# One pipeline of 64 slots through two cross-attention layers and into the first MLP

**Profiler page.** How to read it: one execution, slowest core, us unless ns; L and a number is a source line. 1 busy time by engine, 2 the same in 40 slices (tenths; PEclk the granted TensorE clock), 3 DMA queues, 4 the chain that set the end, 5 groups by cost and what they waited for, 6 DMA issues and landing times. The chain is left out here.

```text
span 1484.5 us, 28453 instructions
## 1 busy us (share of the span) xinstructions
PE 1415.8 (95%) x11575; PEld 1267.4 (85%) x11575; DVE 895.1 (60%) x1929; ACT 626.4 (42%) x1053; POOL 340.5 (23%) x322
## 2 busy tenths in 40 slices
PE   4999999999999899999999999997998989997898
PEld 3899999999998679999999999985887888887787
DVE  6566756666666656666757666664513477776322
ACT  4534334343433543434334343443423346665521
POOL 4201101101001111101101101021753035554654
PEclk8999999999999989999999999997999999998899
DMA  5000000000000000000000000000000000001000
GB/s 173 30 29 2 29 20 11 30 1 30 29 1 30 1 29 2 29 30 1 29 11 20 30 1 30 29 1 3 25 0 8 1 1 1 0 0 61 4 29 28
DMA packets 28984, 30.26 MB, mean 20 GB/s; under 512 B 651, under 2 KB 28883, under 8 KB 28883
## 3 DMA queue, kind: packets, MB, share of 16 engines
q1 hardware_dynamic: 28658, 28.72, 6.0%
q10 hardware_dynamic: 226, 0.10, 0.0%
HBM read 26.72 MB, written 2.10 MB: 19 GB/s over the span
## 5 line engine op out<-in xcount | busy, mean ns | idle before, releaser
L296 POOL TENSOR_TENSOR WLO<-W,WHI 128x512 fp32r<-128x512 f32 x68 | 85.1, 1283 | 770.3 <-DVE WHI L623 770.3
L168 PE MATMUL bank<-SRC_HI,WHI 128*128 128x512 f32 (+1 forms) x576 | 230.3, 400 | 4.0 <-PEq L256 4.0
L169 PE MATMUL bank<-SRC_LO,WHI 128*128 128x512 f32 (+1 forms) x576 | 229.3, 398 | 0.0
L170 PE MATMUL bank<-SRC_HI,WLO 128*128 128x512 f32 (+1 forms) x576 | 229.0, 398 | 0.0
L570 DVE STREAM_TRANSPOSE PRT<-PR 32x256 f32<-32x256 f32 x512 | 223.4, 436 | 8.4
L591 DVE TENSOR_TENSOR CLO<-bank,CHI 128x512 fp32r<-128x512 f32 x128 | 88.1, 691 | 141.7 <-ACT CHI L502 141.5
L478 ACT ACTIVATE QT<-bank,PB 128x512 f32<-128x512 f32 x128 | 88.3, 690 | 189.6 <-PE bank L170 189.5
L168 PE MATMUL bank<-WHI,CHI 128*128 128x256 f32 x512 | 154.6, 302 | 0.0
L168 PE MATMUL bank<-WHI,SRC_HI 128*128 128x256 f32 x512 | 149.4, 292 | 0.0
L170 PE MATMUL bank<-WHI,CLO 128*128 128x256 f32 x512 | 145.1, 283 | 0.0
L169 PE MATMUL bank<-WLO,CHI 128*128 128x256 f32 x512 | 145.1, 283 | 0.0
(11 more groups left out here) (182 smaller groups left out, 2973.4 us busy)
## 6 DMA issues: line engine op xcount, KB each, us to landing
W<-in_wall SPq DMA_DIRECT2D x18, 1024.0 KB, 5.5
V<-in_ctx SPq DMA_DIRECT2D x4, 512.0 KB, 5.3
X<-in_x SPq DMA_DIRECT2D x4, 512.0 KB, 6.4
mlp_w<-in_w SPq DMA_DIRECT2D x2, 1024.0 KB, 8.8
out<-X SPq DMA_DIRECT2D x4, 512.0 KB, 2.9
W<-in_qw SPq DMA_DIRECT2D x1, 256.0 KB, 4.0
W<-in_kw SPq DMA_DIRECT2D x1, 256.0 KB, 4.2
W<-in_vw SPq DMA_DIRECT2D x1, 256.0 KB, 5.0
```

The costliest lines, as they stand in the source:

```text
L168: e.matmul(dst, a_hi, b_hi, start=start, stop=False, **kw)
L169: e.matmul(dst, a_hi, b_lo, start=False, stop=False, **kw)
L170: return e.matmul(dst, a_lo, b_hi, start=False, stop=stop, **kw)
L296: i = e.tensor_tensor(WLO[a][:, j, :, :], W[a][:, j, :, :], WHI[a][:, j, :, :].bitcast(F32), ALU.subtract)
```

**Starting point.**

| | before |
|---|---|
| median of 3 runs | 1488.25 us (1487.54 to 1488.77) |
| the profiled execution | 1486.25 us, its span 1484.5 us |
| mean granted TensorE clock | 0.976 |
| TensorE busy | 1415.8 us, 95% |
| VectorE busy | 895.1 us, 60% |
| ScalarE busy | 626.4 us, 42% |
| GpSimd busy | 340.5 us, 23% |

**Reference program.**

```python
def _cross_attention(q_in, kv_in, wq, bq, wk, bk, wv, bv, wo, bo, bias_k, bias_v):
    qh = (q_in @ wq + bq).reshape(b, q_len, H, K)
    kh = (kv_in @ wk + bk).reshape(b, t, H, K)
    vh = (kv_in @ wv + bv).reshape(b, t, H, K)
    kh = jnp.concatenate([kh, jnp.broadcast_to(bias_k, (b, 1, H, K))], axis=1)
    vh = jnp.concatenate([vh, jnp.broadcast_to(bias_v, (b, 1, H, K))], axis=1)
    logits = jnp.einsum('bqhk,bthk->bhqt', qh, kh) / scale
    weights = jax.nn.softmax(logits, axis=-1)
    ctx = jnp.einsum('bhqt,bthk->bqhk', weights, vh).reshape(b, q_len, H * K)
    return ctx @ wo + bo
...
x = x + _cross_attention(_layer_norm(x, ...), xf_1, ...)
x = x + _cross_attention(_layer_norm(x, ...), xf_2, ...)
h = _layer_norm(x, ln_mlp_scale, ln_mlp_offset)
x = x + jax.nn.gelu(h @ w_fc1 + b_fc1, approximate=False) @ w_fc2 + b_fc2
```

**Patch.** Both layers become one loop of 64 slots; slot n has the front half of unit n and the back half of unit n-1, across the layer boundary too. The statistics and the normalization of group g for layer k come at fixed slots near the end of the layer before, one group in a slot. In a slot the keys come first, then the queries, and the values go to the banks of the keys. The MLP moves into the same block, written out in 32 steps; its first four up-projections stand between the last scores and the last back half. The context is given already turned and is loaded, rounded and split in pieces of 512 tokens without TensorE. The first weight set is loaded in three parts. The bias differences are made once for all heads and no longer by GpSimd for each pair.

```diff
-            def slots(e, L, slot):
-                slot(L, L * UNITS, 0, L * HP, None, False)
...
+            def stats_at(n):
+                if 0 <= n <= 1:
+                    return 0, n + 2
+                for k in range(1, NL + 1):
+                    if 0 <= n - (k * UNITS - 2) < (G if k < NL else 3):
+                        return k, n - (k * UNITS - 2)
+                return None
+            def apply_at(n):
+                if 0 <= n <= 2:
+                    return 0, n + 1
+                for k in range(1, NL + 1):
+                    if 0 <= n - (k * UNITS - 1) < (G if k < NL else 2):
+                        return k, n - (k * UNITS - 1)
+                return None
# sync: the loads
+                    w0 = wall[0].rearrange("j (c p) n -> p j c n", p=P)
+                    ctx_load(0)
+                    e.dma_start(W[0][:, 1:3, :, :], w0[:, 1:3, :, :]).then_inc(w_first, 16)
+                    x_load(0)
+                    e.dma_start(W[0][:, 0, :, :], w0[:, 0, :, :]).then_inc(w_second, 16)
+                    ctx_load(1)
+                    x_load(1)
+                    e.dma_start(W[0][:, 3, :, :], w0[:, 3, :, :]).then_inc(w_in[0], 16)
+                    for g in (2, 3):
+                        x_load(g)
+                        e.wait_ge(ctx_lo, g - 1)
+                        ctx_load(g)
# tensor: start and slots
-                    for g in range(G):
-                        e.wait_ge(ctx_in_g[g], 16)
...
-                        for c in range(DC):
-                            for p in range(GT):
-                                i = e.transpose(CB[g % 2][c][:, p * P:(p + 1) * P], cin[g % 2][:, p, c * P:(c + 1) * P],
-                                                ident[:, :])
+                    e.wait_ge(ctx_lo, 1)
+                    e.wait_ge(w0_lo, 1)
+                    keys(0)
+                    values(0, 0)
+                    values(0, 1)
+                    norm_turn(e, norm, 0, 0, TB)
+                    e.wait_ge(w0_lo, 2)
+                    e.wait_ge(norm.lo, DC)
+                    queries(0)
+                    e.wait_ge(q_out, 2)
+                    norm_turn(e, norm, 0, 1, PROJ)
+                    bias_sums(0)
+                    scores(0)
+                    for n in range(1, SLOTS):
...
+                        keys(n)
...
+                        e.wait_ge(norm.lo, (n // UNITS * G + min(n % UNITS, G - 1) + 1) * DC)
+                        queries(n)
+                        values(n, 0)
+                        if bias is not None:
+                            e.wait_ge(q_out, 2 * n + 2)
+                            bias_turns(*bias, PROJ, n - 1)
+                        weighted(n - 1)
+                        values(n, 1)
+                        if turned_now is not None:
...
+                            norm_turn(e, norm, *turned_now, PROJ)
+                        if g == 0:
+                            bias_sums(n)
+                        scores(n)
+                        output(n - 1)
...
+                    e.wait_ge(w_split, NL * HP + 1)
+                    for q in range(4):
+                        up(q)
+                    e.wait_ge(sub_done, SLOTS)
+                    bias_turns(NL - 1, G - 1, (TB[1], None), SLOTS - 1)
+                    weighted(SLOTS - 1)
+                    e.wait_ge(ptb_out, NL * G)
+                    norm_turn(e, norm, NL, 1, TB)
+                    output(SLOTS - 1)
...
+                    for q in range(4, MQ + 4):
+                        if q < MQ:
+                            up(q)
...
+                        down(q - 4)
# vector: a slot
+                    for n in range(1, SLOTS):
...
+                        softmax(n - 1)
...
+                        if now is not None:
+                            norm_rstd(e, norm, *now)
+                            norm_apply(e, norm, *now)
+                        if took is not None:
...
+                            norm_stats(e, norm, *took)
+                        weighted_rest(n - 1)
+                        if g == 2 and pair + 1 < NL * HP + 1:
+                            round_set(pair + 1, 1 - a)
...
+                        shifted(n)
+                        settle(n - 1)
# host
-        "ctx": given("ctx_2048").reshape(TOK, D),
+        "ctx": given("ctx_2048").reshape(TOK, DC, P).transpose(2, 1, 0),
```

More of the change, by code:

```diff
@@ L231, in program @@
             bw_turned, bw_out, ptb_turned, ptb_out = sem("bw_turned"), sem("bw_out"), sem("ptb_turned"), sem("ptb_out")
[L233 to L239, removed]
-                return None
-            def slots(e, L, slot):
-                slot(L, L * UNITS, 0, L * HP, None, False)
[L248 to L254, removed]
+            LAG, NB = 4, 4
@@ new lines, in program @@
+            MQ = G * FC
+            b2b = sb("m0b2b", [P, D], scope=ph)
+            gh, gl = sb("m0gh", [P, 2, 512], F32R, scope=ph), sb("m0gl", [P, 2, 512], F32R, scope=ph)
+            GH = gh[:, 0, :], gh[:, 1, :], CHI[:, 0, :], CHI[:, 1, :]
+            GL = gl[:, 0, :], gl[:, 1, :], CLO[:, 0, :], CLO[:, 1, :]
+            GF = [V[0][:, 0:2, :], V[0][:, 2:4, :], QT[:, 0, :], QT[:, 1, :]]
+            GF = [t.rearrange("p t n -> p (t n)") if j < 2 else t for j, t in enumerate(GF)]
+            TB = logits[:, 0, :], logits[:, 1, :]
@@ new lines, in bias_at, with scale_chunk @@
+            def bias_at(n):
+                if n >= 1 and (n - 1) // G % HP == HP - 1:
+                    return (n - 1) // UNITS, (n - 1) % G
+                return None
+            def scale_chunk(e, k, g, c, banks):
+                q = (k * G + g) * DC + c
+                prm = norm_prm(k)
+                e.wait_ge(norm.turned, q + 1)
+                if q >= DC:
+                    e.wait_ge(norm.lo, q - 1)
+                e.activation(HT[:, c, :], banks[c][:, :], ACT.Identity, scale=prm[:, c:c + 1],
+                             bias=prm[:, 2 + c:3 + c]).then_inc(norm.full, 1)
+                e.activation(SRC_HI[:, 1, c, g * GTOK:(g + 1) * GTOK], banks[c][:, :], ACT.Identity,
+                             scale=prm[:, c:c + 1], bias=prm[:, 2 + c:3 + c]).then_inc(norm.scaled, 1)
@@ new lines, in _ @@
+                    e.dma_start(b2b[:, :], b_fc2.partition_broadcast(P)).then_inc(b2_in, 16)
+                    e.wait_ge(ctx_lo, 4)
+                    load(1, 1)
+                    for m in range(2, SETS):
+                        e.wait_ge(w_split, m - 1)
+                        e.wait_ge(bw_done, m - 1)
+                        load(m, m % 2)
+                    e.wait_ge(w_split, SETS - 1)
+                    for j, w in enumerate((qw, kw, vw)):
+                        e.dma_start(W[0][:, j, :, :], w.rearrange("(c p) n -> p c n", p=P)).then_inc(wr_in, 16)
@@ L306, in _ @@
[L306 to L314, removed]
+                        i.then_inc(w_split, 1)
@@ new lines, in _ @@
+                    e.wait_ge(w0_hi, 2)
+                    e.tensor_tensor(WLO[0][:, 0, :, :], W[0][:, 0, :, :], WHI[0][:, 0, :, :].bitcast(F32),
+                                    ALU.subtract).then_inc(w0_lo, 1)
+                    norm_lo(e, norm, 0, 0)
+                    e.wait_ge(w_hi, 1)
+                    e.tensor_tensor(WLO[0][:, 3, :, :], W[0][:, 3, :, :], WHI[0][:, 3, :, :].bitcast(F32),
+                                    ALU.subtract).then_inc(w_split, 1)
+                    for n in range(SLOTS + 1):
+                        pair, a, g = unit(n)
+                        if n < SLOTS and g == 2 and pair + 1 < NL * HP + 1:
+                            split(pair + 1, 1 - a)
+                        if apply_at(n) is not None:
+                            norm_lo(e, norm, *apply_at(n))
@@ new lines, in queries @@
+                    def queries(n):
+                        pair, a, g = unit(n)
+                        toks = slice(g * GTOK, (g + 1) * GTOK)
+                        for h in range(2):
+                            if n >= 1:
+                                e.wait_ge(q_out, 2 * n - 1 + h)
+                            else:
+                                e.wait_ge(v_out, h + 1)
+                            for c in range(DC):
+                                i = three(e, PROJ[h][:, :], WHI[a][:, 0, c, h * K:(h + 1) * K],
+                                          WLO[a][:, 0, c, h * K:(h + 1) * K], SRC_HI[:, 1, c, toks],
+                                          SRC_LO[:, 1, c, toks], c == 0, c == DC - 1)
+                            i.then_inc(q_done, 1)
@@ new lines, in values @@
+                    def values(n, j):
+                        pair, a, g = unit(n)
+                        into = PROJ[2 + j] if n else PROJ[j]
+                        if n:
+                            e.wait_ge(k_out, 2 * n + j + 1)
+                        for p in range(2):
+                            t = g * GT + 2 * j + p
+                            for c in range(DC):
```

(200 more changed lines are left out.)

567 lines of the change are left out of this document (253 added, 314 removed).

**Outcome.** Change in run time: -2.9%.

The changed kernel takes 1445.11 us (median of 4 runs, 1444.7 to 1445.79) against 1487.89 us for the kernel before in the same comparison (1486.84 to 1488.77): a ratio of 0.9712, 95% interval 0.97 to 0.9725, about 43 us less. The profiled execution's span is 1442.9 us.

The account below looks back on a forecast made before the run. TensorE, without idle time at full clock inside a layer, was taken as the bound, so gains lie at its breaks: 12 + 37 - 5 = 44 us off, so 1444 us, 8 in 10 between 1434 and 1460.

Parts of the forecast that it names:

- the start: Before the first slot: keys at 11 to 15 us, queries still wait for the first normalization; 12 us gained after stalls.
- the two boundaries: Between the layers and before the MLP: lost time comes back, with about 2 us at each for restarting; together about 37 us.
- The matmuls stay the same in number: Whole kernel: the count of matmuls does not change; no gain or loss was entered for them.
- Layer boundary: From 512.1 to 534.01 us: 21.9 us pass for half a slot of work, about 7.5; 14.4 us lost, much to the clock.
- the restart: TensorE restarting at the lower clock behind each of the two boundaries: about 2 us more at each.
- Stalls of the normalization slots: Eight to ten slots: VectorE takes on a normalization of some 5 us, which just fits into 14.9; 5 us of stalls.
- an overfilled VectorE: Normalization slots: TensorE stalls and drops its clock; ten slots at 10 us more give about 1540 us; chance of slower 0.04.
- slot 0 ends some 15 us earlier, less stalls, 12 remain: Start: queries wait until about 23 us; stalls of the first slots, while VectorE still normalizes, leave 12 us.
- Boundary to the MLP: From 1011.4 to 1037.80 us: 26.4 us pass, 18.9 of them lost; restarting at the lower clock adds about 2.
- 18.9 lost: Boundary to the MLP: the part of the 26.4 us there counted as lost, and so as gain.

**Why the prediction was right.**

Forecast were 1444 us, as 12 us from the start, 37 from the two boundaries and 5 lost to stalls. Measured were 1445.1 us. The mechanism held; two terms were too large, by 4.8 and 6.4 us, and gains that were not in the sum made up for them. That the time was met to about 1 us is luck: without the largest of these gains, the regrouped bias matmuls, the kernel took 1453.2 us.

**The main cause: TensorE's stream is no longer broken where it was.** Before, it was full at full clock inside a layer, so only the breaks could give time. By the start of the score matmuls in each slot (the marks), the changed kernel gains 7.2 us up to slot 4, 18.1 us from slot 28 to 36, 14.5 us from slot 60 to the end of the MLP, and 2.3 us in the 48 slots between. With the back half between the layers put alone again, and nothing else, the kernel took 1460.0 us, 14.9 more, with three waits back (3.1, 3.0 and 1.4 us) and a clock of 0.66 over the 20 us around them.

**Not in the sum: the bias matmuls, 8.1 us.** The change also gathered the four fp32 bias matmuls of an output projection, which stood between its fp32r matmuls. Put apart again, they made the kernel 8.1 us slower over eight projections (6.02 us each in place of 4.86): 4.7 us of it around the layer boundary and 3.5 around the one to the MLP, by the marks. "The matmuls stay the same in number" was true, but missed that their order has a price.

**Layer boundary: forecast 16.4, measured 18.1 us.** The forecast took 21.9 us for half a slot of work, 7.5 of it needed, and added 2 for the restart. As a whole it was right in size: the break put back cost 14.9 us in time and 16.2 by the marks. Of the 18.1 us, 4.7 are the bias matmuls, so 13.4 are left for the break less what the normalization slots lose. The restart was taken too high: in the trace before, only the first three distances of the 512-column matmuls behind the break are longer (from 534.01 to 535.44 us, 0.43 to 0.57 us in place of 0.23), an estimate of 0.7 us lost.

**Stalls of the normalization slots: forecast 5 us, and it is the slot's order that keeps them small.** VectorE's normalization fits into a slot beside the softmax; TensorE lost about 0.9 us in each of two slots at the layer boundary. With queries before keys the kernel took 1459.6 us, 14.5 more, of which 11 at the layer boundary in three waits of up to 3.7 us for fresh low parts and the slower clock behind them (0.91). The prediction named an overfilled VectorE as the danger; what came here is the same stall and clock in a smaller form, but for GpSimd's low parts, and keys first avert it. The slots without a normalization take the same 348.52 us for 24 slots in either order.

**Start: forecast 12, measured 7.2 us: too large.** The step that failed is "slot 0 ends some 15 us earlier, less stalls, 12 remain": the stalls were taken too small. Slot 0's scores did come 13.6 us earlier, but 6.5 us of it were given back by slot 4. 4.5 us of that lie between the scores of slots 0 and 1: the weighted values of slot 0 wait 2.84 us for the softmax, after which the stretch from 44 to 50 us has a clock of 0.78, and one of two token groups that were turned on TensorE ahead of the first scores is now turned there; the other follows in the next slot. Which share each of these has was not tried. With the normalization put ahead of the first keys the kernel took 1447.4 us, 2.3 more, and the scores of slot 4 came 3.7 us later; the early keys are thus a third to a half of the start's gain.

**Boundary to the MLP: forecast 20.9, measured 14.5 us: too large.** Without the 3.5 us of the bias matmuls it is 11.0. The step that failed is that all of the "18.9 lost" would come back, and 2 for the restart. New waits took the place of the old ones: TensorE stands still 5.66 us for the low parts of the second MLP weight, which GpSimd makes behind a piece of work whose input comes later, and 1.8 us for a normalization, and the clock from 995 to 1000 us falls to 0.55. With GpSimd's two pieces exchanged the wait for the weight vanished and the kernel took 1441.2 us in the median, 3.9 less; the intervals touch, and the one execution with a trace, at 1446.1 us, waited 4.06 us for a normalization instead. For the same reason the break put back here, with the first up-projections behind the last back half, cost only 4.9 us: the up-projections, moved, covered the wait for the weight.

**Not in the sum: 2.3 us inside the layers.** Each 24 slots are 1.16 us shorter, 0.05 us a slot. It is not the order of queries and keys, which left it as it was; its source stays open.

The clock's part is seen in the rows. In both traces the distance of 512-column matmuls is 0.43 us in the stretches at the lower clock (535.01 to 535.44 us before, 25.64 to 26.07 us after the change, where the granted clock from 23 to 29 us is 0.50, or 1.2 GHz) and 0.23 to 0.24 us at 1.00; so a break costs its idle time and then a stretch at half rate. The Trainium skill (TensorE: Matmul & The Clock Gate, section "Wait — 56ns, not 53.3ns?") gives 426.7 and 215.7 ns for this distance at the two clocks; the trace agrees with the first, and at full clock shows some 8% more than the second for these matmuls.

**What to carry to other kernels.**

Where the profile shows one engine full at full clock, count the breaks of its stream: time from the first idle until the stream runs again, less the work in it; for the layer boundary that sum gave 14.4 us, and the break put back alone cost 14.9. Then ask of each new neighbour what it waits for: work that needs no fresh result (keys of the context) goes ahead of work that does, and give a helper engine that works in order the piece that is ready first. Here, small matmuls set between those of the main stream cost 0.4 us a time beyond their own; gather them.

**What the runs showed of the hardware.**

Going from the fp32r matmuls of an output projection to its fp32 bias matmuls and back costs TensorE time: with the eight bias instructions of a projection (two for each of four matmuls) in one row and not in four pairs it is 1.16 us shorter, about 0.4 us for each of the three switches saved. The type alone is not the reason. The weighted values are fp32 too and stand between fp32r matmuls; this is their row in the changed kernel:

```profile
178.53 0.28 PE L169 MATMUL bank<-WHI,SRC_LO 128*128 128x256 f32 x1
178.65 1.95 PE L471 MATMUL bank<-PRT,V 128*128 128x128 f32 x16
180.35 0.36 PE L167 MATMUL bank<-WHI,SRC_HI 128*128 128x256 f32 x1
180.55 0.28 PE L168 MATMUL bank<-WLO,SRC_HI 128*128 128x256 f32 x1
180.67 0.28 PE L169 MATMUL bank<-WHI,SRC_LO 128*128 128x256 f32 x1
```

They begin 0.12 us after the last fp32r matmul, the usual distance (180.55 to 180.67), and only the 0.20 us behind the first one after them is 0.08 too long. Ahead of a pair of bias matmuls the distance is 0.21 us (517.04 to 517.25 with the bias matmuls apart), and the pair takes 0.62 us (to 517.87) where two of the eight in one row take 0.48. What the bias matmuls have of their own is 32 rows in place of 128; that was not changed alone, so the cause is open.

VectorE's scaling of normalized rows slows down beside GpSimd. These are two of its rows in the timeline of the changed kernel, and the second one's stretch with the busy times (VectorE third, GpSimd fifth):

```profile
967.62 1.38 DVE L127 TENSOR_SCALAR XN<-X,mv,rs 128x256 f32<-128x256 f32 x4
...
1003.91 5.08 DVE L127 TENSOR_SCALAR XN<-X,mv,rs 128x256 f32<-128x256 f32 x4
```

```profile
1005.00:1010.00 5.00, 3.17 (x25) 2.82 (x24) 5.00 (x5) 1.54 (x3) 5.00 (x4) 1.00 0.00 0
```

Four of them take 5.08 us where four took 1.38 at 967.62 us with GpSimd idle; from 1005 us on GpSimd is busy 5.00 of 5.00 us. That is 1.27 us each, about the 1.3 us of one GpSimd instruction there. The Trainium skill (SBUF — State Buffer, section "SBUF: two separate sides") says that the two engines share a pair of ports as an exclusive lock, which a GpSimd operation, or a VectorE operation in a mode with two ports, holds for its whole instruction; the trace agrees with that, at nearly four times the duration. That the scaling ran in such a mode no run here shows.
